# Second-layer projection, norm and gate in the attention loop, and paired 64-row products

## The chip, the cores and the metric

The kernel runs on one core of one Trainium2 chip. The core has five engines that work at the same time, each through its own queue of instructions, and wait for one another on semaphores: TensorE (matrix products and transposes, PE in the profile), VectorE (DVE), ScalarE (ACT), GpSimd (POOL) and SyncE (SP, which here only issues DMA transfers). The metric is the time of one execution in microseconds, lower is better.

## The reference

64 images of 96 by 96 pixels become 36 patches each, with a class token 37 tokens of 192 numbers. Then two transformer layers with 12 heads of 16, the second with a mixture of experts:

```python
h = tokens + positions                                   # (64, 37, 192)
h = h + attention_1(layernorm(h))                        # no output projection
x = layernorm(h)                                         # input of layer two
x = x + proj(attention_2(layernorm(x) * g1 + b1)) + proj_b
xn = layernorm(x) * g2 + b2                              # second norm
logits = xn @ gate_w                                     # (tokens, 8 experts)
# the two best experts of every token, softmax over their two logits
out = h + x + sum over the two of gate * (gelu(xn @ w1 + b1) @ w2 + b2)
```

All is float32 at the interface; the products of the experts are made of float16 high and low parts.

## The kernel before

**Tiles.** Three images make a tile of 111 tokens (`TT`), 22 tiles (`NT`). Tokens lie on partitions, tile after tile, in `h` and `xall`. Tile t uses half t % 2 of the double buffers.

**Stages, in order of time.** (1) Embedding: SP brings two tiles of patches at a time (`load_group`, double buffer, freed by `em_done`), TensorE multiplies them (L343). Between the first groups SP also brings constants and the q/k weights. (2) Attention loop of layer one, `step(t, p)` for each of 22 tiles. (3) The same loop for layer two. (4) A loop over 22 tiles for the output projection: `oproj_t` transposes the attention's result (L518, L519), `oproj` multiplies (L494, L495), VectorE adds (`o_add`, L823) and takes statistics. (5) A loop over 22 tiles for the second norm and the gate: `n_ln` (L686, L846), transposes `n_t` (L528, L529), gate products `n_g` (L535, L536), and the rows of the experts' input split in two float16 parts (ScalarE L1143, POOL L1262 and L1263). (6) Routing on VectorE (from L875) with a few products. (7) The experts: gathers by POOL, products L577 and L590, scatters by POOL. In stages 4 and 5 SP stores the split rows to DRAM for the gathers, and then the residual `h`.

**One step of the attention loop on TensorE**, in the order of its queue: scores of tile t (L402, 12 products with 32 rows each); `attend` for tile t - 1 (L434); `queries` of tile t + 1 (L373 with 128 rows, L375 with 68 rows, for three slots of 128 columns); `max_t`, the transpose of the row maxima (L411); `o_t`, the transposes of the attention's result (L442); `first_keys`; the scores again, transposed (`scores_t`, L418), with the maxima now subtracted; `more_keys`; `values` (L390, L391); `tr`, the transposes of the normed input of tile t + 2 (L367, L368). The 68 rows are the last 64 of the 192 inputs and four constant rows (`AUG`), through which bias, mask and the helper columns come in.

**The other engines in a step.** VectorE: `maxes` (L734, two halves of the score banks), `m_ev` (adds the maxima to q, L728), `take` (division by the sums, L742, L748), `ln` (L686), `k_ev` (copies k out of PSUM, L723), statistics (L669, L678), and in 16 of 22 steps one expert's weights' low parts (`low_w1` L758, `low_w2` L764, `low_bias` L770), after each group's second to fourth step. ScalarE: `o_ev` (L1068), `q_ev` (copies q, L1044), the exponentials (L1073), `v_ev` (L1050), `xt_ev` (two evictions of the transposes, L1056 and L1057, in layer two L1059 and L1060), and the weights' high parts. POOL: `deviation` (L1203, L1205, L1207) and sums of layer one; in layer two's loop it has nothing to do; in stage 4 it makes deviations and adds the residual (L1251).

The order of work is written by hand in each engine's block; nothing is planned by a program. Loops over tiles are hardware loops (`Fori`) of two steps on TensorE, of four on VectorE and ScalarE; the first and last steps are written out.

## Time and profile before

| | us |
|---|---|
| median of 3 runs | 739.29 |
| lowest and highest | 734.67, 745.53 |
| profiled execution, own time | 736.49 |
| its span in the trace | 734.7 |
| TensorE busy in the span | 620.3 (84%) |
| VectorE, POOL, ScalarE busy | 388.5, 311.3, 264.1 |
| mean granted TensorE clock | 0.895 |

The span goes from the first to the last instruction; the own time holds 1.8 us around it. Busy times are sums over instructions, so that of an engine can be high without the engine setting the end. A clock of 1.0 is 2.4 GHz, of 0.5 it is 1.2 GHz.

### The profile page before, as it was taken

How to read it: one execution, taken by the hardware profiler on the slowest of the kernel's cores; microseconds unless marked ns; L12 is line 12 of the kernel's file. 1: busy time of each engine (PE TensorE's matmuls, PEld its weight loads, DVE VectorE, ACT ScalarE, POOL GpSimd, SP SyncE). 2: the span in 40 equal slices, each digit the busy share in tenths (PEclk: the TensorE clock that was granted, in tenths of full speed). 3: DMA queues.
4: the chain of work that ended last, by engine and by line, in shares of the span. 5: the costliest groups of instructions: out<-in, count | busy, mean ns of one | idle time of the engine just before them, and what ended most of it. 6: DMA issues, size and time to landing. Idle time of an engine off the chain costs nothing.

```text
span 734.7 us, 20738 instructions
## 1 busy us (share of the span) xinstructions
PE 620.3 (84%) x7240; PEld 538.8 (73%) x7241; DVE 388.5 (53%) x869; ACT 264.1 (36%) x561; POOL 311.3 (42%) x486
## 2 busy tenths in 40 slices
PE   6598999999997899999998764740699999999981
PEld 5598887878786688888887653640488888888871
DVE  3233457676765245665665355777634545445450
ACT  0000344555543145665664532420043333333310
POOL 1233145455555200000000496424248888888753
PEclk9899999999998589999999795555589999999996
DMA  4636102112020001121100001140013333333322
GB/s 153 181 112 175 25 1 75 54 43 75 15 84 2 0 2 44 43 75 54 43 0 18 19 0 26 49 130 1 22 45 50 59 54 56 60 52 58 54 29 27
DMA packets 29958, 37.87 MB, mean 52 GB/s; under 512 B 3895, under 2 KB 24608, under 8 KB 29927
## 3 DMA queue, kind: packets, MB, share of 16 engines
q1 hardware_dynamic: 19943, 27.24, 12.8%
q0 software_dynamic: 9984, 10.23, 9.3%
q8 instruction: 18, 0.29, 0.2%
q14 instruction: 13, 0.11, 0.0%
HBM read 28.40 MB, written 9.06 MB: 51 GB/s over the span
## 4 chain that ended last, share of the span: by engine, by line
PE 65%; issue 10%; DVE 8%; DMA 7%; POOL 6%; DVEq 1%; POOLq 1%; ACT 1%; SPq 0%; ACTq 0%
PE psum L577 10%; PE psum L373 10%; PE psum L590 8%; PE psum L375 8%; PE psum L343 5%; PE psum L418 5%; PE psum L402 4%; DMA embbuf<-in_x 4%; PE psum L434 4%; DMA out<-wqka,row_of 2%; PE psum L442 2%; POOL out L1298 2%; PE psum L390 2%; PE psum L391 2%; DVE xn L846 2%
## 5 line engine op out<-in xcount | busy, mean ns | idle before, releaser
L373 PE MATMUL psum<-xt_a,wqka 128*128 128x111 f32 x528 | 112.4, 296 | 2.7 <-ACT xt_b L1057 1.8
L1298 POOL DMA_INDIRECT out<-wqka,row_of x52 | 92.1, 1772 | 34.7 <-DVE wqka L994 18.6
L375 PE MATMUL psum<-xt_b,wqkb 68*128 68x111 f32 x528 | 105.2, 282 | 0.0
L373 PEld LDWEIGHTS psum<-xt_a,wqka 128*128 128x128 f32 x528 | 82.5, 197 | 15.0 <-issue 7.4
L375 PEld LDWEIGHTS psum<-xt_b,wqkb 68*128 68x128 f32 x528 | 83.2, 198 | 0.0
L734 DVE TENSOR_REDUCE mx<-psum 111x6 f32<-111x666 f32 x88 | 70.6, 844 | 23.7 <-PE psum L402 23.1
L1073 ACT ACTIVATE ptbuf<-psum 111x666 f32<-111x666 f32 x88 | 59.0, 723 | 61.0 <-PE psum L418 61.0
L1245 POOL TENSOR_SCALAR wqka<-wqka 111x384 f32<-111x384 f32 x1 | 1.2, 1201 | 157.7 <-DMA wqkb<-in_route 157.7
L994 DVE TENSOR_SCALAR wqka<-psum,gate_of 128x192 f32<-128x192 f32 x52 | 19.3, 413 | 88.9 <-DMA out<-wqka,row_of 74.9
L1203 POOL TENSOR_SCALAR vareps<-meanvar 111x1 f32<-111x1 f32 x88 | 25.8, 293 | 91.3 <-DVE meanvar L678 91.2
L343 PE MATMUL psum<-embbuf 128*111 128x192 f32 x264 | 50.0, 355 | 16.5 <-DMA embbuf<-in_x 16.3
L343 PEld LDWEIGHTS psum<-embbuf 128*111 128x111 f32 x264 | 47.8, 195 | 18.0 <-issue 17.5
L577 PE MATMUL psum<-wqka,w1ah 128*128 128x256 f16 x312 | 60.8, 276 | 0.2 <-issue 0.2
L1171 ACT ACTIVATE qxbuf<-psum 128x1536 f32<-128x1536 f32 x26 | 37.7, 1452 | 64.3 <-DVE wqkb L987 35.3
L1207 POOL TENSOR_TENSOR rstd<-vareps,half 111x1 f32 (+1 forms) x88 | 51.2, 582 | 5.6
L723 DVE COPY ktbuf<-psum 128x333 f32<-128x333 f32 x44 | 22.2, 505 | 58.6 <-PE psum L375 58.6
L590 PE MATMUL psum<-w2h,wqkb 128*128 x312 | 51.2, 246 | 0.0
L1164 ACT COPY wqka<-psum 128x768 f16<-128x768 f16 x26 | 20.8, 798 | 84.0 <-PE psum L563 84.0
L402 PE MATMUL psum<-ktbuf,qt 32*111 32x111 f32 x1056 | 38.7, 276 | 6.9 <-issue 6.9
L577 PE MATMUL psum<-xl,w1bl 66*128 66x256 f16 x156 | 43.4, 278 | 0.0
L577 PE MATMUL psum<-wqka,w1bh 128*128 128x256 f16 x156 | 43.2, 277 | 0.0
L577 PE MATMUL psum<-wqka,w1al 128*128 128x256 f16 x156 | 43.1, 276 | 0.0
(179 smaller groups left out, 1392.6 us busy)
## 6 DMA issues: line engine op xcount, KB each, us to landing
embbuf<-in_x SPq DMA_DIRECT2D x11, 666.0 KB, 4.0
embbuf<-in_w SPq DMA_DIRECT2D x24, 192.0 KB, 3.8
embbuf<-in_w SPq DMA_DIRECT2D x8, 576.0 KB, 4.2
embbuf<-in_w SPq DMA_DIRECT2D x8, 384.0 KB, 3.4
xrows<-xall SPq DMA_DIRECT2D x11, 144.0 KB, 1.9
out<-h SPq DMA_DIRECT2D x2, 432.0 KB, 3.6
out<-wqka,row_of POOLq DMA_INDIRECT x52
wqka<-in_wqk_a SPq DMA_DIRECT2D x1, 768.0 KB
```

The costliest lines, as they stand in the source:

```text
L343: last = nc.tensor.matmul(allbanks[6 + j % 2][0:TT, 0:DIM], patches[:, p, j, c, :], wemb[:, c, :], start=(c == 0), stop=(c == KC - 1))
L373: nc.tensor.matmul(ps[:, m * TT:(m + 1) * TT], wqka[:, l, c0:c0 + P], xt_a[:, p, :], start=True, stop=False)
L375: last = nc.tensor.matmul(ps[:, m * TT:(m + 1) * TT], wqkb[0:AUG, l, c0:c0 + P], xt_b[:, p, :], start=False, stop=True)
L402: last = nc.tensor.matmul(s_ps[0:TT, i, m * TT:(m + 1) * TT], qt[r0:r0 + SLOT, p, m, :], kt[r0:r0 + SLOT, p, m, :], start=True, stop=True)
L418: last = nc.tensor.matmul(s_ps[0:TT, i, m * TT:(m + 1) * TT], kt[r0:r0 + SLOT, p, m, :], qt[r0:r0 + SLOT, p, m, :], start=True, stop=True)
L577: last = nc.tensor.matmul(o, w[0:k, bass.ds(w1o + c * P, P)], xx, start=(n == 0), stop=(n == len(terms) - 1))
L590: nc.tensor.matmul(ps_y[:, j * DIM:(j + 1) * DIM], a[:, n:n + P], w[:, bass.ds(w2o + c * DIM, DIM)], start=(c == 0 and j == 0 and a is hh[ ...
L734: last = V.tensor_reduce(mx[:, :].rearrange("p (i c) -> p i c", c=SLOT)[:, i:i + 2, 0:MT], s_ps[0:TT, i:i + 2, 0:MT * TT].rearrange("p i ( ...
L1073: A.activation(pt[:, i:i + 2, :], s_ps[0:TT, i:i + 2, 0:MT * TT], ACT.Exp, scale=HD ** -0.5).then_inc(s["exp"], 1)
L1171: A.activation(h32, psum[:, 3 * p:3 * p + 3, :].rearrange("p b n -> p (b n)"), ACT.Gelu, scale=1.0 / (XS * W1S)).then_inc(gelu, 1)
L1207: pool.tensor_tensor(rstd[:, which, bass.ds(t, 1)], vareps[:, which, p:p + 1], half[:, :], ALU.pow).then_inc(rstd_in[which], 1)
L1298: pool.indirect_dma_start(out, bass.IndirectOffsetOnAxis(ap=row_of[:, a:a + 1], axis=0), yg[:, s_ % 2, j, :], None, bounds_check=last_row, ...
```

## The change

**Pairs.** The inputs are now split as rows 0 to 127 (`xt_a`) and rows 64 to 191 (`xt_c`, a new third eviction). A query is `xt_a` with 128 rows plus the last 64 rows of `xt_c`; a key is `xt_c` with 128 rows plus the first 64 rows of `xt_a`. The two 64-row products then use different halves of TensorE's rows and different banks, one after the other in the queue. Bias, mask and helper columns are no longer rows of the product: they are constants of (128, 333) for q and k (`slot_q`, `slot_k`), added by VectorE when it takes both out of PSUM (`qk_ev`). ScalarE's `q_ev` is gone. The transposes of the input go to the bank of the values, that of the maxima to the bank of the attention's result.

**The second layer's loop.** Step t of layer two also has: transposes of the attention result of tile t - 2 and of the scaled normed rows of tile t - 5 (`post_transposes`), their eviction by ScalarE (`post_ev`), projection of tile t - 2 and gate of tile t - 5 (`post_products`, called in the next step), VectorE's sums, statistics and norm (`post_sums`, `post_norms`, `post_rows`), POOL's deviation, residual, scaling by `ln2w` (was VectorE's L846) and low parts. Five more turns (t = 22 to 26) follow the last step. Stages 4 and 5 are gone. TensorE writes out seven first steps of layer two instead of one. SP brings the projection's weights early, and stores rows and residual chunk by chunk.

```diff
@@ SP
+            for i, dst in enumerate((slot_q, slot_k)):
+                sp.dma_start(dst[:, :, :], slot_in[:, i]).then_inc(slots_in, 16)
             with sp.Fori(4, NG - 1, 2) as g:
...
             for n, (t0, k) in enumerate(CHUNKS):
+                for t in range(t0, t0 + k, 2):
+                    m = min(2, t0 + k - t)
+                    sp.wait_ge(row_split, t + m)
+                    store(xrows, xall, t, m, rows_out)
...
@@ TensorE
+                def first_rows(o, ps, xx, p, l):
+                    for m in range(MT):
                         c0 = (o + m) * P
+                        nc.tensor.matmul(ps[:, m * TT:(m + 1) * TT], wqka[:, l, c0:c0 + P], xx[:, p, :],
+                                         start=(m == 0), stop=False, skip_group_check=True)
...
+                def last_rows(p, l=l, s=s):
+                    for m in range(MT):
+                        nc.tensor.matmul(q_ps[:, m * TT:(m + 1) * TT], wqkb[D1:P, l, m * P:(m + 1) * P],
+                                         xt_c[D1:P, p, :], start=False, stop=True, skip_group_check=True)
+                        last = nc.tensor.matmul(k_ps[:, m * TT:(m + 1) * TT], wqkb[0:D1, l, m * P:(m + 1) * P],
+                                                xt_a[0:D1, p, :], start=False, stop=True, skip_group_check=True)
+                    last.then_inc(s["qk_done"], 1)
...
                 def step(t, p):
                     scores(t, p)
                     if inside(t, -1):
                         attend(t - 1, 1 - p)
+                    if l == 1 and inside(t, -3):
+                        post_products(t - 1)
                     if inside(t, 1):
                         queries(t + 1, 1 - p)
-                    max_t(t)
                     if inside(t, -1):
                         o_t(t - 1)
+                    max_t(t)
                     if inside(t, 1):
-                        first_keys(1 - p)
+                        keys(t + 1, 1 - p)
+                        if l == 1:
+                            last_rows(1 - p)
                     scores_t(t, p)
                     if inside(t, 1):
-                        more_keys(1 - p)
+                        if l == 0:
+                            last_rows(1 - p)
                         values(t + 1, 1 - p)
                     if inside(t, 2):
                         tr(t + 2, p)
+                    if l == 1 and inside(t, -2):
+                        post_transposes(t, p)
@@ VectorE
+                def qk_ev(t, p):
+                    dve.wait_ge(s["qk_done"], t + 1)
+                    for dst, ps, const, done in ((qt, q_ps, slot_q, s["q_ready"]), (kt, k_ps, slot_k, s["k_ready"])):
+                        V.tensor_tensor(dst[:, p, :, :].rearrange("p m t -> p (m t)"), ps[:, 0:MT * TT],
+                                        const[:, l, :], ALU.add).then_inc(done, 1)
...
                 def step(t, p):
                     maxes(t)
+                    if l == 1:
+                        post_sums(t - 1, 1 - p)
                     m_ev(t, p)
                     if inside(t, -1):
-                        take(t - 1)
+                        take(t - 1, 1 - p)
+                    if l == 1:
+                        if inside(t, 1):
+                            qk_ev(t + 1, 1 - p)
+                        if inside(t, 3):
+                            ln(t + 3, 1 - p)
+                        post_norms(t, p)
+                        post_rows(t, p)
+                        return
                     if inside(t, 3):
                         ln(t + 3, 1 - p)
+                    if inside(t, -2):
+                        block_stats(t - 2, p)
                     if inside(t, 1):
-                        k_ev(t + 1, 1 - p)
+                        qk_ev(t + 1, 1 - p)
...
@@ ScalarE
+                def begin(t, p):
                     if inside(t, -1):
                         o_ev(t - 1)
-                    if inside(t, 1):
-                        q_ev(t + 1, 1 - p)
+                    if l == 1 and inside(t, -5):
+                        n_high(t - 5, 1 - p)
+
+                def finish(t, p):
                     exps(t)
                     if inside(t, 1):
                         v_ev(t + 1, 1 - p)
                     if inside(t, 2):
                         xt_ev(t + 2, p)
+                    if l == 1 and inside(t, -2):
+                        post_ev(t)
@@ POOL
+            def second_layer(t, p):
+                deviation(3, t, p)
+                residual(t)
+                if inside(t, -1):
+                    norm_rows(t - 1, 1 - p)
+                if inside(t, -2):
+                    n_low(t - 2, p)
```

## Rows read from the trace of the kernel before

**Rows 1.** Busy time by stretch: columns, engines' busy us, TensorE's clock, DMA share, GB/s.
```profile
76.10:228.00 151.90, 143.78 (x2199) 122.26 (x2198) 101.69 (x234) 75.43 (x166) 72.43 (x150) 1.00 0.14 42
228.00:258.70 30.70, 23.40 (x215) 19.81 (x214) 10.48 (x30) 6.68 (x15) 10.64 (x26) 0.61 0.00 1
258.70:399.20 140.50, 137.95 (x2120) 118.27 (x2119) 81.75 (x154) 80.23 (x160) 0.00 (x0) 0.99 0.12 34
399.20:487.40 88.20, 59.40 (x368) 50.32 (x367) 48.48 (x161) 32.71 (x137) 51.09 (x133) 0.69 0.10 27
```

**Rows 2.** The chain of waits, one step of layer one: start us, us, what.
```profile
133.13 0.78 PE psum L402 x24
...
135.04 0.22 PE psum L375 x2
...
137.01 0.78 PE psum L418 x24
137.79 0.40 PE psum L373 x2
...
139.94 0.59 issue
```

**Rows 3.** Timeline of VectorE, layer one: start us, us, line, operation, tiles, [idle before].
```profile
112.12 1.60 DVE L734 TENSOR_REDUCE mx<-psum 111x6 f32<-111x666 f32 x2
114.25 0.51 DVE L728 TENSOR_TENSOR qt<-psum,qt 128x333 f32<-128x333 f32 x1 [0.52 <-PE psum L411]
...
116.87 0.51 DVE L723 COPY ktbuf<-psum 128x333 f32<-128x333 f32 x1 [1.30 <-PE psum L375]
...
118.61 1.36 DVE L764 SCALAR_TENSOR_TENSOR w2l<-embbuf,w2h 128x1152 f32 x1
119.88 1.60 DVE L734 TENSOR_REDUCE mx<-psum 111x6 f32<-111x666 f32 x2
```

**Rows 4.** Timeline of ScalarE, layer two.
```profile
316.05 0.44 ACT L1059 ACTIVATE xt_a<-psum,lnw 128x111 f32<-128x111 f32 x1
316.40 0.43 ACT L1060 ACTIVATE xt_b<-psum,lnw 64x111 f32<-64x111 f32 x1
...
321.07 1.34 ACT L1073 ACTIVATE ptbuf<-psum 111x666 f32<-111x666 f32 x2 [1.20 <-PE psum L418]
```

**Rows 5.** Timeline of TensorE, in the projection's loop and the gate's.
```profile
416.62 0.49 PE L495 MATMUL psum<-wqkb,xt_b 65*111 65x192 f32 x2
416.95 0.26 PE L518 MATMUL psum<-ident,xn 111*128 111x111 f32 x1
417.05 0.26 PE L519 MATMUL psum<-ident,xn 111*64 111x111 f32 x1
...
455.34 0.41 PE L535 MATMUL psum<-gatew,xt_a 128*111 128x8 f32 x2
455.68 0.54 PE L536 MATMUL psum<-gatew,xt_b 64*111 64x8 f32 x2
456.30 0.45 PE L528 MATMUL psum<-ident,xn 111*128 111x111 f32 x1
```

**Rows 6.** Groups by line, POOL, whole span: busy us, mean ns, idle before.
```profile
L1207 POOL TENSOR_TENSOR rstd<-vareps,half 111x1 f32 (+1 forms) x88 | 51.2, 582 | 5.6
L1203 POOL TENSOR_SCALAR vareps<-meanvar 111x1 f32<-111x1 f32 x88 | 25.8, 293 | 91.3 <-DVE meanvar L678 91.2
L1205 POOL COPY mean<-meanvar 111x1 f32 (+1 forms) x88 | 16.8, 191 | 0.0
L1251 POOL TENSOR_TENSOR h<-h,xall x22 | 13.1, 596 | 0.0
L1263 POOL TENSOR_TENSOR xall<-xn,xall 111x128 f32 x22 | 11.6, 525 | 0.0
```

**Rows 7.** Timeline of POOL, layer one.
```profile
148.51 1.04 POOL L1203 TENSOR_SCALAR vareps<-meanvar 111x1 f32<-111x1 f32 x1
```

**Rows 8.** DMA issues by line: count, KB each, median us to landing.
```profile
embbuf<-in_x SPq DMA_DIRECT2D x11, 666.0 KB, 4.0
```

**Rows 9.** Timeline of TensorE in the embedding, the fifth image group.
```profile
34.64 7.62 PE L343 MATMUL psum<-embbuf 128*111 128x192 f32 x28 [8.36 <-DMA embbuf<-in_x]
```

More of the change, by code:

```diff
@@ L136, in build @@
         onorm = sb("onorm", [TT, DIM])
+        projw, ln2w, ob, yb = (qxbuf[:, i * 2 * DIM:(i + 1) * 2 * DIM].rearrange("p (c d) -> p c d", d=DIM)
+                               for i in range(4))
+        ln2w, ob, yb = ln2w[0:TT], ob[0:TT], yb[0:TT]
+        at_x = 8 * DIM
+        xpost_a = qxbuf[:, at_x:at_x + 2 * TT]
+        xpost_b = qxbuf[0:D1 + 1, at_x + 2 * TT:at_x + 4 * TT]
+        logits = qxbuf[0:TT, at_x + 4 * TT:at_x + 4 * TT + NT * EXPERTS].rearrange("p (t e) -> p t e", e=EXPERTS)
         spare = wqka[:, :, :].rearrange("p l n -> p (l n)")
         NE = NT * EXPERTS
-        first, second, oh, cnt, place, logits = (
-            spare[0:TT, i * NE:(i + 1) * NE].rearrange("p (t e) -> p t e", e=EXPERTS) for i in range(6))
+        first, second, oh, cnt, place = (
+            spare[0:TT, i * NE:(i + 1) * NE].rearrange("p (t e) -> p t e", e=EXPERTS) for i in range(5))
         etf = wva[0:1, :, :].rearrange("p l n -> p (l n)")[:, 0:NS * EXPERTS].rearrange(
@@ L461, in step, with enter @@
                         tr(t + 2, p)
-                if l == 0:
-                    tr(0, 0)
-                    queries(0, 0)
-                    first_keys(0)
-                    more_keys(0)
-                    values(0, 0)
-                tr(1, 1)
-                step(0, 0)
-                with pe.Fori(1, NT - 4, 2) as t:
+                    if l == 1 and inside(t, -2):
+                        post_transposes(t, p)
+                def enter(l, s):
+                    tr(0, 0, s, l)
+                    queries(0, 0, l, s)
+                    keys(0, 0, l)
+                    last_rows(0, l, s)
+                    values(0, 0, l, s)
+                    tr(1, 1, s, l)
+                if l == 0:
+                    enter(0, s)
+                    head = 1
+                else:
+                    pe.wait_ge(late_in, 16 * 5)
+                    pe.wait_ge(proj_in, 16 * 4)
+                    head = 7
+                for t in range(head):
+                    step(t, t % 2)
+                with pe.Fori(head, NT - 4, 2) as t:
                     step(t, 1)
@@ L499, in pair @@
-            def pair(first, second):
-                def two(t):
-                    first(t + 1, 1)
-                    second(t, 0)
-                    first(t + 2, 0)
-                    second(t + 1, 1)
-                first(0, 0)
-                two(0)
-                with pe.Fori(2, NT - 3, 2) as t:
-                    two(t)
-                first(NT - 1, 1)
-                second(NT - 2, 0)
-                second(NT - 1, 1)
-            def oproj_t(t, p):
-                pe.wait_ge(nn, t + 1)
-                if not isinstance(t, int) or t >= 2:
-                    pe.wait_ge(ot_ready, t - 1)
-                nc.tensor.transpose(bank[p][:, 0:TT], xn[:, p, 0:P], ident[0:TT, 0:TT])
-                nc.tensor.transpose(bank[p][0:D1, P:P + TT], xn[:, p, P:DIM], ident[0:TT, 0:TT]).then_inc(ot_done, 1)
@@ L539, in _ @@
-            pair(n_t, n_g)
+                if l == 1:
+                    for t in range(NT, NT + 5):
+                        post_transposes(t, t % 2)
+                        post_products(t)
+            pe.wait_ge(end_in, 16)
             pe.wait_ge(tri_loaded, 16)
@@ L745, in take @@
                         dve.wait_ge(h_in, t)
-                    tile = (onorm[:, :] if l == 0 else
-                            oall[:, bass.ds(t, 1), :].rearrange("p a d -> p (a d)"))
+                    if l == 1 and (not isinstance(t, int) or t >= 2):
+                        dve.wait_ge(post_t, t - 1)
+                    tile = onorm[:, :] if l == 0 else ob[:, p, :]
                     V.tensor_tensor(tile.rearrange("p (h d) -> p h d", d=HD), a_ps[:, :, 0:HD],
@@ L793, in _, with four @@
                 ln(2, 0)
-                k_ev(0, 0)
+                qk_ev(0, 0)
                 if l == 1:
                     block_stats(NT - 1, 1)
-                step(0, 0)
-                for t in range(1, 3):
-                    step(t, t % 2)
-                with dve.Fori(0, LE) as e:
+                def four(e):
                     step(4 * e + 3, 1)
@@ L807, in _ @@
                     low_bias(e + l * LE)
+                for t in range(3):
+                    step(t, t % 2)
+                if l == 1:
+                    four(0)
+                with dve.Fori(l, LE) as e:
+                    four(e)
                 for t in range(4 * LE + 3, NT):
@@ L1251, in residual @@
                 pool.tensor_tensor(hs, hs, xs, ALU.add).then_inc(resd, 1)
-            with pool.Fori(0, NT - 1, 2) as t:
-                for p in range(2):
-                    deviation(3, t + p, p)
-                    residual(t + p)
             def n_low(t, p):
@@ L1303, in _ @@
             pool.wait_ge(cleared, 16)
-            pool.wait_ge(rows_out, 16 * NT)
+            pool.wait_ge(rows_out, 16 * 2 * sum(-(-k // 2) for _, k in CHUNKS))
             gather_x(0)
@@ L1394 @@
         "ident": np.eye(P, dtype=np.float32), "aug": aug,
+        "slots": slots.transpose(1, 2, 0, 3),
         "route": route, "tri": tri, "keep": keep_low,
```

390 lines of the change are left out of this document (195 added, 195 removed).

## The prediction

> **What bounds the kernel now.** I read the busy time by stretch first [rows 1]. In both attention loops TensorE is busy 144 of 151.9 us and 138 of 140.5 us, at the full clock. From 399.2 to 487.4 it is busy 59 of 88.2 us at a mean clock of 0.69, and no engine is busy much more: last step of layer two, then output projection, then second norm with the gate, each a loop of 22 short tiles that wait for one another. That stretch, under attention, is the prize. Second, the chain of waits over one step of layer one [rows 2]: a step is 6.81 us of TensorE (133.13 to 139.94) plus 0.59 us at every second step, the loop's return. Third, VectorE's order in a step [rows 3], because its maxima, its addition and its key eviction lie between TensorE's parts. Last, the prices of what is moved [rows 4 to 7] and the transfers of the first stage [rows 8, 9].
>
> The sum is made against the profiled execution: span 734.7, own time 736.5 us. The median of the three runs, 739.3, lies 2.8 us above it, inside their spread of 10.9.
>
> **Part 1, the paired products.** A product of 128 by 128 by 111 takes 0.22 us whether 128 or 68 rows are used [rows 2]. Now there are 12 a tile (2.64 us): 3 slots, queries and keys, two row parts. After, 6 with 128 rows (1.32) and 6 with 64 rows, query on the upper rows and key on the lower ones, in different PSUM banks. No row shows two halves side by side; the nearest has four quarters: 12 score products (24 records) in 0.78 us, 0.065 each, 3.4 times as dense as the 0.22. Bounds for the six: 0.66 us (full overlap) and 1.32 (none). I take 0.66, since quarters overlap nearly wholly. So -0.66 a tile. But the first full product after the row-quarter products costs 0.40 for 0.22 [rows 2], and the new phase adds one such change of shape: +0.18 in layer one; in layer two it stands before the transposed scores and adds another boundary, for which I take 0.1. The Trainium skill (TensorEngine Tiling, Key Properties) says that a change of tiling mode drains the engine, which speaks against this part; the trace agrees with 0.18 us.
>
> TensorE's step is then 6.81 - 0.66 + 0.18 = 6.33 in layer one, 6.6 with half of 0.59.
>
> **Part 2, who evicts.** ScalarE's copy of q goes. VectorE adds a constant to q and then to k, two operations of 0.51 instead of one, and both wait for the last pair, which in layer one now comes after the transposed scores. Maxima to addition stays 2.13 (112.12 to 114.25); addition to eviction was 2.62 and is 2.40 with 0.66 of products where 0.88 were; the two evictions, 0.42 plus 0.51, a hand-over of 0.14, and 0.88 from the scores' start to the maxima: 6.48. So VectorE's chain, not TensorE's 6.33, sets a plain step. With weight splitting the cycle is 2.13 + 2.40 + 1.50 (eviction to splitting: 1.74 from 116.87 to 118.61 in [rows 3], one statistics pair of 0.66 moved ahead, one eviction of 0.42 more) + the splitting (0.87, 1.27, 1.14): 6.90, 7.30, 7.17. The loop's return lifts the first of them to 7.07. Four steps are 28.1 us. Layer one: 16 x 7.02 + 5 x 6.75 = 146 instead of 151.9 [rows 1]: **-6**. So most of the 0.66 us is lost to the evictions.
>
> **Part 3, start and change of layer.** Two constants of 333 KB each enter SP's queue ahead of the fifth image group, the size of one group of 666 KB (4.0 us to landing, [rows 8]). TensorE already waits 8.36 us for that group [rows 9], and later groups follow from freed buffers, so nothing hides it: **+4.4**, the 4.0 and 0.4 for two more issues on SP; bounds 3 and 6, since that wait may run at another rate than a single group. The projection weights load after the late constants and delay only the first expert's weights: nothing, unless the splitting at step 3 waits, then some 2. Entering layer one: -0.3. Between the layers TensorE runs at a clock of 0.61 [rows 1]; half-clock products cost twice, so two tiles save 1.3 each and lose 1 to evictions: **-1.5** of 30.7.
>
> **Part 4, the moved work.** Per tile, at the full clock: two projection products of 0.33 (416.62 to 416.95), two gate products that took 0.96 together at half clock (455.34 to 456.30, with a short wait), so 0.45; four transposes of 0.1, the start of the second after the first in that stage [rows 5]: 1.5 us. Step of layer two: 6.81 - 0.66 + 0.18 + 0.1 + 1.5 = 7.9, with half of the loop's return 8.1, and 0.1 for some nine more waits in TensorE's queue: 8.2 against 140.5/20 = 7.03. Steps 5 to 20: 16 x 1.17 = 18.7; the four before them, with less of it, +0.3: **+19**.
>
> Does another engine pass 8.2? ScalarE: exponentials 1.34, values, three transposed evictions started 0.35 apart (316.05 to 316.40, [rows 4]), then the new eviction of 0.65, then the projection waits for it. From the end of the transposed scores that is 3.4 us, and from the projection on TensorE back to the same point 4.5: a ring of 7.9. It fits, with 0.3 to spare, the tightest place. VectorE: maxima 1.6, sums 0.45, addition, reciprocal and product, two evictions, norm, statistics, second norm: 6.3 and 0.8 of splitting; its late maxima have 1.2 us of cover, since the projection stands before the maxima's transpose. POOL: deviation 0.29 + 0.19 + 0.58, residual 0.6, scaling twice 0.6, low halves 0.9 [rows 6]: 3.8, hidden. ScalarE's copy of the normed rows stands before its weight conversions and exponentials and waits for POOL; POOL is done about 2.3 into the step, the exponentials are due at 6.2, conversion up to 1.7 between: 1.8 us of slack. SP stores rows between chunks; the gathers need them some 40 us later.
>
> **Part 5, what stays behind.** From the last scores (399.2) to routing (487.4) were 88.2 us. After: the last attention with its projection, 9.6 us. Then five drain turns at half clock. The last tile's chain: division 0.8, two turns of transposes, eviction, products 2.5 each, sum and statistics 1.3. POOL still has its queue of 3.7 a tile, which puts the last deviation at 10.6 and the last scaled rows at 14.6; one more turn and the gate: 16.7. Together 26.3: **-62**. Bounds: 12 (POOL never queues) and 22 (turns of 3.5).
>
> **Sum:** 4.4 - 0.3 - 6 - 1.5 + 19 - 62 = -46.4; 736.5 - 46.4 = **690 us**. Routing and experts keep their instructions.
>
> **Rivals.**
> *The pairs do not overlap.* For: only quarters are seen together. Against: their 3.4. Price 0.66 x 44 = 29, both layers having the pair on their chain: 719. Chance 0.08. Half of that overlap lost (0.33 x 44 = 15): 705, chance 0.07. In the Trainium skill (TensorE: Matmul & The Clock Gate, Measured speedup) four row tiles give 3.07 times; an estimate from that page, the same share for two, is 1.54 times, and the sum would be 699.
> *ScalarE's ring sets layer two.* It has 0.3 us to spare; every further wait on it counts. At 9.2 a step, 20 x 1.0 more: 710. For: ScalarE evicts just before TensorE asks. Chance 0.15.
> *The moved work does not hide at all.* (88.2 - 8.1)/22 = 3.6 us a tile comes back in each step: 10.2 instead of 8.2 would be 730, the full 3.6 on top of 6.8, 733. Against: every term above is shorter. Chance 0.06.
> *Slower.* ScalarE's row copy waits for POOL with the exponentials behind it, and attention for them. It decides once POOL needs over 1.8 us more from the statistics to the scaled rows (2.9 now); with POOL three times as slow, beside a busy VectorE, 4 us a step: 690 + 16 x 4 = 754. For: one operation of POOL with a mean of 0.29 [rows 6] is seen at 1.04 [rows 7]; against: the mean itself. Chance 0.03.
> The forecast itself has 0.61.
>
> **Numbers.** Own range: layer two at 7.8 to 8.6 a step, drain 12 to 22, constants 3 to 6, layer one 140 to 150: 674 to 704. To leave out no more than 2 in 10 it takes in the pair and most of ScalarE's rival: 674 to 719. Two per cent, about what a measurement of this kernel tells from no change, is 15 us. Faster by that: the forecast, the pairs and the ring, 0.91, less 0.04 for both of these together: 0.87. Within: 0.09. Slower: 0.04.
>
> **What would show it.** Layer-one scores start 6.5 to 7.3 us apart, TensorE waiting before them for VectorE's key eviction. Three pairs of 64-row products take 0.7 (right) or 1.3 us. Layer-two scores 8.0 to 8.4 apart; more, with TensorE waiting before the projection for ScalarE's eviction, is the ring. Last scores to first routing operation 26 us. The fifth image group lands 4 to 5 us later. It would be wrong if TensorE's clock fell inside the loops, or if POOL's spans grew.

## The result, and the profile after

The changed kernel takes 0.915 of the time of the kernel before, 95% interval 0.907 to 0.923; this ratio leaves out executions over 1.5% above the fastest of the same kernel. The median of all five is 677.94 us (669.91 to 691.9), against 735.84 in the same series. The profiled execution has a time of 677.94 us and a span of 676.0. Forecast were 690 us and a range from 674 to 719. The direction held, but the gain was larger: 0.915 of 735.84 is 673.3 us, and two more series of the same kernel gave 672.91 and 671.33 us, so its usual time lies just below the range. The step that failed is the start, where the forecast had a loss of 4.1 us and the traces show a gain of 5.5.

Busy time by stretch, after, from layer one's scores(0) to its scores(21), to layer two's scores(1), to its scores(21), to routing; columns as in [rows 1], whose four rows these answer:

```profile
70.60:217.10 146.50, 139.57 (x2202) 119.53 (x2201) 109.33 (x257) 68.08 (x167) 75.79 (x153) 0.94 0.15 44
217.10:247.10 30.00, 21.87 (x214) 17.86 (x214) 10.94 (x30) 6.06 (x14) 10.90 (x24) 0.61 0.00 1
247.10:403.10 156.00, 154.21 (x2323) 136.12 (x2322) 109.59 (x260) 88.04 (x212) 62.48 (x132) 0.99 0.17 46
403.10:429.90 26.80, 17.40 (x166) 13.66 (x165) 9.20 (x32) 7.96 (x26) 18.50 (x45) 0.71 0.19 52
```

Read the first number behind each stretch: 151.9, 30.7, 140.5 and 88.2 us have become 146.5, 30.0, 156.0 and 26.8. TensorE is busy 154.2 of 156.0 us in layer two: the moved work stands in a loop that has hardly a hole left (one of 0.19 us a step remains, below). And the clock of the first stretch is 0.94 where it was 1.00, which matters below. Beside the forecast, with a second profile of the unaltered changed kernel (called `a_ref2` below):

| stretch, us | before | forecast | after | `a_ref2` |
|---|---|---|---|---|
| start to scores(0) | 76.1 | 80.2 | 70.6 | 70.6 |
| layer one | 151.9 | 145.9 | 146.4 | 140.2 |
| change of layer | 30.7 | 29.2 | 30.0 | 28.4 |
| layer two | 140.5 | 159.5 | 156.0 | 156.0 |
| last scores to routing | 88.2 | 26.2 | 26.8 | 26.2 |
| routing and experts | 247.3 | 247.3 | 246.1 | 246.6 |

The fifth image group's start on TensorE, after, answers to [rows 9]:

```profile
29.15 1.29 PE L352 MATMUL psum<-embbuf 128*111 128x192 f32 x3 [3.61 <-DMA embbuf<-in_x]
```

TensorE waits 3.61 us where it waited 8.36, with 666 KB of constants more (and 24 KB of weights less) in the queue ahead of this group.

The paired products in the chain of waits, after, one step of layer one (answers to [rows 2]):

```profile
154.78 0.29 PE psum L403
155.07 0.11 PE psum L403
...
155.52 0.10 PE psum L403
155.63 0.53 PE psum L412 x2
```

Each product leaves two records, and L403 (queries) runs with L405 (keys) beside it. The six products take 154.78 to 155.63, 0.85 us, of which 0.18 is the longer first piece (0.29 for 0.11), the change of shape that the forecast priced at 0.18; the rest is 0.67 against the 0.66 of full overlap.

VectorE, after, the splitting step that answers to [rows 3]:

```profile
144.46 1.60 DVE L757 TENSOR_REDUCE mx<-psum 111x6 f32<-111x666 f32 x2
146.47 0.51 DVE L751 TENSOR_TENSOR qt<-psum,qt 128x333 f32<-128x333 f32 x1 [0.41 <-PE psum L434]
...
148.78 0.51 DVE L746 TENSOR_TENSOR qt<-psum,oall 128x333 f32<-128x333 f32 x1 [0.43 <-PE psum L405]
...
150.22 0.95 DVE L794 SCALAR_TENSOR_TENSOR w1bl<-embbuf,tmp_l 66x768 f32 x1
...
151.36 1.59 DVE L757 TENSOR_REDUCE mx<-psum 111x6 f32<-111x666 f32 x2
```

Maxima to addition is 2.01 us (forecast 2.13), addition to the eviction of q 2.31 (2.40), that eviction to the splitting 1.44 (1.50), the splitting itself 1.14 (1.14).

ScalarE and TensorE, after, one step of layer two (ScalarE answers to [rows 4], TensorE's products to [rows 5]):

```profile
332.47 0.34 ACT L1113 COPY qxbuf<-psum 128x222 f32<-128x222 f32 x1
332.69 0.36 ACT L1114 COPY qxbuf<-psum 64x222 f32<-64x222 f32 x1
```

```profile
331.38 0.89 PE L424 MATMUL psum<-ktbuf,qt 32*111 32x111 f32 x24
332.19 0.79 PE L457 MATMUL psum<-ptbuf,vt 111*32 111x111 f32 x24
333.10 0.58 PE L492 MATMUL psum<-qxbuf 128*111 128x192 f32 x2
333.52 0.49 PE L493 MATMUL psum<-qxbuf 65*111 65x192 f32 x2
333.85 0.27 PE L496 MATMUL psum<-gatew,qxbuf 128*111 128x8 f32 x2
334.05 0.36 PE L498 MATMUL psum<-gatew,qxbuf 64*111 64x8 f32 x2
334.33 0.92 PE L384 MATMUL psum<-xt_a,wqka 128*128 128x111 f32 x6
...
339.36 0.89 PE L424 MATMUL psum<-ktbuf,qt 32*111 32x111 f32 x24
```

One step is 331.38 to 339.36, 7.98 us. Projection and gate products occupy 333.10 to 334.33, 1.23 us. ScalarE's second eviction (L1114) ends at 333.05 and the projection starts at 333.10, for TensorE waits for that eviction. For what it sat idle before the projection (L492, its loading of weights included) between 300 and 395 us is in the trace as (us, times):

```profile
  ACT qxbuf L1114: 4.3, 12
```

That is 0.36 us in each of twelve steps. The chain of waits, after, in the next step runs through ScalarE:

```profile
337.20 0.79 PE psum L441 x24
...
338.02 0.04 ACT ptbuf L1106
...
340.80 0.25 ACT qxbuf L1114
341.05 0.04 issue
341.09 0.58 PE psum L492 x2
```

From one projection to the exponentials on TensorE (333.10 to 338.02) are 4.92 us, from there through ScalarE to the next projection (341.09) 3.07: the ring of 7.98 us is the step. How much TensorE loses by it, the last step shows, where its wait is absent:

```profile
404.07 0.78 PE L457 MATMUL psum<-ptbuf,vt 111*32 111x111 f32 x24
404.79 0.58 PE L492 MATMUL psum<-qxbuf 128*111 128x192 f32 x2
```

From the attention's products to the projection are 0.72 us there and 0.91 in the step above (332.19 to 333.10), so the wait costs the products 0.19 us a step (the 0.36 above is counted on the loading of weights), and TensorE's own work would take some 7.8.

### The profile page after: what moved, and what is told of

It reads as the page before. It is cut to its first block, busy times and chain, and to the rows that moved or that the text cites. A ratio compares the mean times of both kernels' runs of the same rounds, so it can differ in the third digit from the quotient of the medians.

```text
span 676.0 us, 20207 instructions
## 1 busy us (share of the span) xinstructions
PE 587.1 (87%) x7240; PEld 514.2 (76%) x7241; DVE 383.3 (57%) x869; ACT 238.5 (35%) x501; POOL 345.9 (51%) x530
## 4 chain that ended last, share of the span: by engine, by line
PE 46%; DMA 15%; issue 12%; POOL 10%; DVE 9%; ACT 6%; SPq 1%; DVEq 1%; POOLq 0%; ACTq 0%
DMA out<-wqka,row_of 12%; PE psum L384 9%; POOL out L1333 7%; PE psum L403 6%; PE psum L352 5%; PE psum L441 5%; DVE mx L757 3%; PE psum L599 3%; PE psum L424 3%; DMA embbuf<-in_x 2%; PE psum L457 2%; PE psum L465 2%; ACT ptbuf L1106 2%; DVE wqka L1031 2%; PE psum L492 2%
## 5 line engine op out<-in xcount | busy, mean ns | idle before, releaser
L1224 POOL TENSOR_SCALAR vareps<-meanvar 111x1 f32<-111x1 f32 x88 | 32.1, 365 | 165.1 <-DVE meanvar L700 165.1
L599 PE MATMUL psum<-wqka,w1ah 128*128 128x256 f16 x312 | 60.4, 275 | 0.2 <-issue 0.2
L1228 POOL TENSOR_TENSOR rstd<-vareps,half 111x1 f32<-111x1 f32 (+1 forms) x88 | 52.8, 600 | 5.9 <-POOL vareps L1224 1.4
L352 PEld LDWEIGHTS psum<-embbuf 128*111 128x111 f32 x264 | 46.0, 189 | 12.8 <-issue 12.4
L424 PE MATMUL psum<-ktbuf,qt 32*111 32x111 f32 x1056 | 41.8, 283 | 7.1 <-DVE ktbuf L746 3.5
L384 PE MATMUL psum<-xt_a,wqka 128*128 128x111 f32 x264 | 43.4, 304 | 3.2 <-ACT xt_b L1089 2.0
L424 PEld LDWEIGHTS psum<-ktbuf,qt 32*111 32x111 f32 x1056 | 34.7, 183 | 14.9 <-issue 12.0
L1243 POOL TENSOR_TENSOR h<-h,onorm 111x192 f32<-111x192 f32 x22 | 13.3, 604 | 60.9 <-DVE onorm L772 60.9
L405 PE MATMUL psum<-xt_a,wqkb 64*128 64x111 f32 x264 | 43.2, 300 | 0.0
L403 PE MATMUL psum<-oall,wqkb 64*128 64x111 f32 x264 | 43.2, 300 | 0.0
L384 PEld LDWEIGHTS psum<-xt_a,wqka 128*128 128x128 f32 x264 | 35.8, 205 | 8.4 <-issue 4.5
```

The lines of the kernel that those rows point to most:

```text
L352: last = nc.tensor.matmul(allbanks[6 + j % 2][0:TT, 0:DIM], patches[:, p, j, c, :], wemb[:, c, :], start=(c == 0), stop=(c == KC - 1))
L384: nc.tensor.matmul(ps[:, m * TT:(m + 1) * TT], wqka[:, l, c0:c0 + P], xx[:, p, :], start=(m == 0), stop=False, skip_group_check=True)
L403: nc.tensor.matmul(q_ps[:, m * TT:(m + 1) * TT], wqkb[D1:P, l, m * P:(m + 1) * P], xt_c[D1:P, p, :], start=False, stop=True, skip_group_ch ...
L405: last = nc.tensor.matmul(k_ps[:, m * TT:(m + 1) * TT], wqkb[0:D1, l, m * P:(m + 1) * P], xt_a[0:D1, p, :], start=False, stop=True, skip_g ...
L424: last = nc.tensor.matmul(s_ps[0:TT, i, m * TT:(m + 1) * TT], qt[r0:r0 + SLOT, p, m, :], kt[r0:r0 + SLOT, p, m, :], start=True, stop=True)
L599: last = nc.tensor.matmul(o, w[0:k, bass.ds(w1o + c * P, P)], xx, start=(n == 0), stop=(n == len(terms) - 1))
```

## The experiments

The experiments were made in three series, each with its own runs of the kernel before on the same chip (medians 746.16, 747.84 and 737.55 us), so ratios are compared across series and total times only within one. Each label has one trace. The burst is 16 matmuls on the identity (32 records), whose result is not used, with which both kernels end the embedding; "entry" is the stretch from its start to layer one's scores(0).

### The start: what the 68 partitions and the constants cost

**`a_ref`**, the changed kernel unaltered. 

> The changed kernel again, beside the three others, for their differences. Its profiled run had TensorE at half clock from 66 to 87 us, in the first two steps of layer one, which took 9.8 and 9.3 us where later steps take 6.5; I expect this to be chance, so a profile without it would be about 6 us shorter (670) and start layer one's third step 6 us sooner. If it is built in, it shows again in every profile.

Measured: 672.91 us, ratio 0.909 (0.899 to 0.920). Fifth group at 31.37 after a wait of 4.64 us, burst at 62.77, layer one 140.0 us, with first steps of 6.36 and 6.37 us: the slow first steps of the profile after are not built in.

**`b_wide`**, the kernel before with the lower part of the query and key weights on 128 partitions instead of 68, the added rows zero.

```diff
-sp.dma_start(wqkb[0:AUG, :, :], wqk_b.rearrange("l p n -> p l n")).then_inc(wqkv_in, 16)
+sp.dma_start(wqkb[:, :, :], wqk_b.rearrange("l p n -> p l n")).then_inc(wqkv_in, 16)
...
-"wqk_b": qk[:, P:], ...
+"wqk_b": np.pad(qk[:, P:], ((0, 0), (0, P - AUG), (0, 0))), ...
```

> The kernel before, with one thing changed: the second part of the q/k weights goes to all 128 partitions (60 rows of zeros more, 768 KB instead of 408). Theory A (that transfer, over 68 partitions, used only a quarter of the DMA engines, and the image group queued behind it waited): the fifth group's products start 8 to 11 us sooner than at 34.6 though more bytes are moved, and the kernel takes 724 to 729 instead of 736. Theory B (the embedding of the profile after was faster by chance, or through its smaller weight transfer): the fifth group lands 2 us later, 737 or 738.

Measured: fifth group at 29.24 after a wait of 3.41 us, burst at 60.05 instead of 66.34, though the transfer carries 768 KB instead of 408. The group came 5.4 us sooner where 8 to 11 were expected; Theory B had it later. The whole is 737.67 us, ratio 0.997 (0.992 to 1.002), no gain, where 7 to 12 us were expected. Layer one's scores(21) came at 228.38, as before at 228.00: the 6.3 us were given back in the entry (12.0 us for 9.7) and the first two steps (10.4 and 7.4 us), where the granted clock fell (below).

**`a_narrow`**, the changed kernel with its 128-partition transfer cut into 68 and 60 partitions.

```diff
-sp.dma_start(wqkb[:, :, :], wqk_b.rearrange("l p n -> p l n")).then_inc(wqkv_in, 16)
+for r0, r1 in ((0, 68), (68, P)):
+    sp.dma_start(wqkb[r0:r1, :, :], wqk_b.rearrange("l p n -> p l n")[r0:r1]).then_inc(wqkv_in, 16)
```

> The changed kernel, with the same 384 KB of weights brought by two transfers, over partitions 0 to 67 and 68 to 127. Theory A: the first is again on few DMA engines; its 204 KB are half of the kernel before, so the fifth group's products start 3 to 7 us later than at 29.2 and the kernel is 3 to 7 us slower than the changed kernel beside it. Theory B: no change beyond 1 us.

(TensorE's wait for the weights counts one transfer more.) Measured: fifth group at 33.17 after a wait of 7.66 us instead of 4.64 and 3.61, burst at 64.34. The whole, 672.94 us (0.910, 0.907 to 0.912), is the same as `a_ref` within noise, where 3 to 7 us more were expected. Against `a_ref` alone the burst is 1.6 us later, but `a_ref` has the latest start of its kind: the six profiles whose start is that of the changed kernel (after, `a_ref`, `a_ref2`, `a_unpaired`, `a_early`, `a_double`) have waits of 3.05 to 4.64 us and bursts at 59.34 to 62.77, mean 60.4. Against this mean the cut costs 3.9 us.

The DMA columns show the cause. Windows of 2 us with TensorE's busy time: the kernel before, then after, then `a_narrow` (columns: us, TensorE's busy time, clock, DMA share, GB/s):

```profile
28.00:30.00 2.00, 0.00 (x0) 1.00 1.02 250
30.00:32.00 2.00, 0.00 (x0) 0.54 0.48 102
32.00:34.00 2.00, 0.00 (x0) 0.50 0.25 94
34.00:36.00 2.00, 1.36 (x4) 0.50 0.15 61
```

```profile
26.00:28.00 2.00, 0.00 (x0) 1.00 1.03 421
28.00:30.00 2.00, 0.85 (x3) 0.71 0.65 261
30.00:32.00 2.00, 2.00 (x8) 0.50 0.00 0
```

```profile
30.00:32.00 2.00, 0.00 (x0) 0.50 0.48 193
32.00:34.00 2.00, 0.83 (x3) 0.50 0.21 88
```

Before, the last 4 us of the queue run at a share of 0.25 and 0.15 of the sixteen DMA engines, at 94 and 61 GB/s: about four engines are at work and the others idle. What they move then is hardly the weights any more: of the 59 packets of 3,072 bytes (a row of weights) or 5,328 (a row of images) that begin in these 4 us, 57 are of images. They are the image groups' rows on the few engines that had the narrow transfer's weights to move first. After, nothing of the kind, 421 GB/s and then done. With the 68 rows cut off again, the tail of 0.21 at 88 GB/s is back. The Trainium skill (DMA: Bandwidth & Descriptors, How many engines (k)) says that such a transfer uses the largest number of engines, at most 16, that divides its slowest dimension; an estimate from it is 4 engines for 68 rows and 16 for 128, and the trace's 0.25 agrees.

**`a_late`**, the changed kernel with its two new constants (333 KB each) queued behind the other late constants.

```diff
-            for i, dst in enumerate((slot_q, slot_k)):
-                sp.dma_start(dst[:, :, :], slot_in[:, i]).then_inc(slots_in, 16)
             with sp.Fori(4, NG - 1, 2) as g:
 ...
+            for i, dst in enumerate((slot_q, slot_k)):
+                sp.dma_start(dst[:, :, :], slot_in[:, i]).then_inc(slots_in, 16)
```

VectorE's wait for the constants moves too, from ahead of its first norm to ahead of its first addition.

> The changed kernel, with the two transfers of the constants (666 KB) moved from ahead of the fifth image group to behind the last of the late constants. By my prediction's price they cost 4 us in the embedding: the fifth group's products would start at 25 or 26 instead of 29.2, and the kernel be 2 to 4 us faster. If their bytes pass beside others on DMA engines that would idle, it makes no difference. The risk is at the entry of layer one, which now waits for them.

Measured: wait 1.98 us, fifth group at 26.97 (-4.4 on `a_ref`), burst at 57.60 (-5.2). That the constants cost time at the start is so in every comparison, but their price is not fixed by this pair. The same move is in `a_all` and `a_fill2` (below), whose bursts come at 56.80 and 59.79, 4.4 and 1.4 us ahead of `a_ref2` beside them, and the mean of the three, 58.1, is 2.4 us ahead of the mean of the six above. But scores(21) come at 211.60 against 212.22, and the whole is 671.2 us (0.909, 0.902 to 0.916): again the gain is gone, the first step of layer one taking 8.67 us instead of 6.36.

### Layer one and two: does the pair hide, and who sets the step

**`a_unpaired`**, three query products, then three key products.

```diff
     for m in range(MT):
         nc.tensor.matmul(q_ps[...], wqkb[D1:P, l, ...], xt_c[D1:P, p, :], ...)
+    for m in range(MT):
         last = nc.tensor.matmul(k_ps[...], wqkb[0:D1, l, ...], xt_a[0:D1, p, :], ...)
```

> The changed kernel with the six products on 64 contraction rows reordered: three on rows 64 to 127 (queries), then three on rows 0 to 63 (keys), in place of one of each kind in turn. Work and results are the same. Theory (the halves overlap, and TensorE sets the step): only the pair at the seam still overlaps, so four or five product slots of 0.11 us a record, some 0.45 to 0.66 us, come back on every tile. Layer-one steps go from 6.4 - 7.2 to about 7.1 - 7.8, layer two's constant 7.99 to about 8.5 - 8.65: 42 steps, +19 to +28 us in all, ratio to the kernel before 0.935 to 0.95. Rival (the steps are set by the ring through ScalarE and VectorE, and the pairing hides nothing): at most +3 us.

Measured: 688.33 us, ratio 0.936 (0.921 to 0.951); a layer-two step 8.29 us against 7.98, a layer-one step 7.00 against 6.70 (mean of nineteen). The pair is on the path that sets the step in both layers, and its rival, at most +3 us, is out. But the price is 0.30 a step, not 0.45 to 0.66. Timeline of TensorE:

```profile
150.40 0.58 PE L403 MATMUL psum<-oall,wqkb 64*128 64x111 f32 x3
150.72 0.36 PE L406 MATMUL psum<-xt_a,wqkb 64*128 64x111 f32 x1
150.82 0.27 PE L403 MATMUL psum<-oall,wqkb 64*128 64x111 f32 x1
150.92 0.27 PE L406 MATMUL psum<-xt_a,wqkb 64*128 64x111 f32 x1
...
151.14 0.49 PE L406 MATMUL psum<-xt_a,wqkb 64*128 64x111 f32 x3
151.57 0.60 PE L413 MATMUL psum<-wva,oall 128*111 128x204 f32 x2
```

The key products do not wait for the last query product: they begin 0.32 us behind the first, and three of the six records run side by side all the same. From the first product to the values it is 1.17 us against 0.85. In this trace a free half took work from further back in the order, which is why only 0.3 of 0.66 was lost. In the profile as a whole, scores(0) to routing took 365.6 us against 350.9 in `a_ref2`: +14.7, where 19 to 28 were expected.

**`a_double`**, the two products of the output projection issued twice.

```diff
+for _ in range(2):
     nc.tensor.matmul(k_ps[0:TT, 0:DIM], xpost_a[:, 0:TT], projw[:, 0, :], start=True, stop=False)
     last = nc.tensor.matmul(k_ps[0:TT, 0:DIM], xpost_b[:, 0:TT], projw[0:D1 + 1, 1, :], start=False, stop=True)
```

> The changed kernel with the two products of the output projection issued twice in each layer-two step (the second writes the same result again). If TensorE alone sets layer two's 7.99 us step: +0.6 to +0.65 a step over 19 to 20 steps in the layer and over the last three behind it, +12 to +14 us in all, and a step of 8.6. If the ring TensorE - ScalarE eviction - TensorE has a part of the step to itself (slack on TensorE): less than +6. The embedding, layer one and what follows the routing stay.

Measured: 688.32 us, ratio 0.932 (0.919 to 0.945). The layer-two step is 8.63 us, +0.65, the whole length of the added products (341.30 and 342.04 in its timeline are the starts of the first and second pair, 0.74 apart with the change of shape). Layer two from scores(1) to scores(21): 167.7 us against 156.0 in `a_ref2`. This shows that the projection lies on the path that sets the step and that the loop has no slack for it. It does not tell TensorE's own work from the ring through ScalarE, as it was meant to: the added products stand in the ring's part on TensorE as well, so either would give the full +0.65. The chain of waits decides, and here too it runs from ScalarE's eviction (341.01) to the projection (341.30). An edit that lengthens ScalarE's part alone was not run. The drain took 6.2 us more, where I had counted 2. Four added pairs stand there, not three, and three of them run at half clock: 0.65 and three times 1.28 us, 4.5 together. The rest fits the clock's fall, 7 us behind scores(21) here and 12 to 15 in the three unaltered profiles.

**`a_early`**, layer one's pairs ahead of its transposed scores, as layer two has them.

```diff
     if inside(t, 1):
         keys(t + 1, 1 - p)
-        if l == 1:
-            last_rows(1 - p)
+        last_rows(1 - p)
     scores_t(t, p)
     if inside(t, 1):
-        if l == 0:
-            last_rows(1 - p)
         values(t + 1, 1 - p)
```

> The changed kernel with layer one's 64-row products issued ahead of the transposed scores, as layer two already has them. Theory (in layer one TensorE waits ahead of the transposed scores for the maxima, and these 0.85 us fill that wait): a layer-one step 0.1 to 0.4 us shorter, 21 steps, -2 to -8 us. Rival (TensorE does not wait there, the order is indifferent, or the transposed scores come later and VectorE's maxima with them): 0 to +4 us.

Measured: 669.79 us, ratio 0.902 (0.892 to 0.912). The nineteen steps behind the first two take 124.8 us against 127.2 in `a_ref`: each is now 6.56 to 6.60 (the last 6.47), where they ran from 6.23 to 7.26. With the pair gone from between VectorE's addition and its evictions, the chain of waits from 141.8 to 156 us holds nothing but TensorE. A gain of 2.5 us in the trace, at the low end of what was expected, and less than the whole can show.

### The entry: why two gains at the start vanished

In some profiles the first steps of layer one took 8.7 to 10.4 us. Windows of TensorE at the entry, after, where layer one started slowly (columns: us, busy, clock, DMA share, GB/s):

```profile
62.00:66.00 4.00, 2.00 (x18) 1.00 0.89 241
66.00:70.00 4.00, 4.00 (x24) 0.55 0.66 158
70.00:74.00 4.00, 3.85 (x35) 0.50 0.00 0
...
86.00:90.00 4.00, 3.86 (x55) 0.89 0.00 0
```

TensorE is busy 2.00 of the 4 us before the drop: it waits 2.0 us for ScalarE's first activations. Then the clock is 0.50, the lower of its two levels (1.2 instead of 2.4 GHz), for some 20 us, and layer one's first two steps take 9.80 and 9.27 us instead of 6.4. The same wait (1.85 us in the kernel before and `b_wide`) stands in every profile without a fill; of ten, five fell and five did not. What parts them is the clock's earlier course. It also falls in the wait for the fifth group, and how long it stays low there goes roughly with how long that wait is (`a_unpaired` is out of line):

| profile | wait for fifth group | then low for | burst at | fell at the entry |
|---|---|---|---|---|
| before | 8.36 | 10.2 | 66.34 | no |
| `a_narrow` | 7.66 | 10.2 | 64.34 | no |
| `a_ref` | 4.64 | 6.8 | 62.77 | no |
| `a_ref2` | 3.71 | 6.8 | 61.15 | no |
| `a_unpaired` | 3.17 | 6.8 | 59.64 | no |
| after | 3.61 | 3.4 | 59.34 | yes |
| `b_wide` | 3.41 | 3.4 | 60.05 | yes |
| `a_early` | 3.37 | 3.4 | 60.01 | yes |
| `a_double` | 3.05 | 3.4 | 59.61 | yes |
| `a_late` | 1.98 | 3.4 | 57.60 | yes |
| `b_fill`, filled | 3.16 | 3.4 | 58.53 | no |
| `a_fill2`, filled | 2.68 | 3.4 | 59.79 | no |
| `a_all`, filled | 1.99 | not low | 56.80 | no |

All times are us. All five that fell at the entry had been low for 3.4 us before, all five that did not for 6.8 or 10.2. So what shortens the first wait also makes the fall likelier that takes the gain back; why, no run here shows.

**`b_fill`**, `b_wide` with eight matmuls of 0.23 us in that wait.

```diff
 tr(0, 0)
+for _ in range(8):
+    nc.tensor.matmul(s_ps[:, 1, 0:P], ident[:, :], ident[:, :], start=True, stop=True)
 queries(0, 0)
```

> The kernel before with two edits: the lower part of the query and key weights padded with zero rows to 128 partitions (which took 6.3 us off the start of TensorE's burst, given back at layer one's entry, where the granted clock fell to half for some 20 us), and eight more matmuls behind the first tile's transposes, 1.87 us in the 2.1 us in which TensorE waits there for the first activations. If the idle stretch at the entry is what the clock answers to: layer one starts at full clock, its scores(21) come at about 220 to 222 us in place of 228, and the whole is 6 us under the kernel before, ratio 0.99. If the clock falls for another reason: as with the padding alone, ratio 0.995 to 1.0, first steps of 8 to 10 us.

Windows of TensorE in it:

```profile
62.00:66.00 4.00, 3.96 (x36) 1.00 1.00 250
66.00:70.00 4.00, 4.00 (x51) 1.00 0.36 81
```

Measured: scores(0) at 68.24, scores(21) at 219.84, as the first theory had it (220 to 222), against 228.38 in `b_wide`. The whole says nothing, 742.42 us (726.78 to 746.21), where 6 us under the kernel before were expected: in its profiled execution the clock stayed low for 65 us from the change of layer on, and layer two's second to fourth step took 12.3 us each.

**`a_ref2`**, the changed kernel unaltered, beside the next two. 

> The changed kernel, unaltered, beside the next two on one chip. Expected 668 to 676 us. In its profile layer one may start at full or at half clock (both were seen): scores(0) to scores(21) 140 us in the first case, some 146 in the second.

Measured: 671.33 us (668.58 to 674.92), ratio 0.913 (0.908 to 0.918). Layer one started at full clock: 140.2 us.

**`a_all`**: the edits of `a_late` and `a_early`, and the eight matmuls of `b_fill` behind the first tile's transposes. 

> The changed kernel with three edits: the two new constants' transfers behind the other late ones (burst at 57.6 alone), layer one's 64-row products ahead of the transposed scores (steps of 6.57 in place of 6.70 alone), and eight matmuls that fill TensorE's wait of 2.0 us behind the first tile's transposes. If the three add up and the clock stays full at the entry: scores(0) at 67 to 68, scores(21) at 204 to 206, whole 663 to 666 us, 6 to 9 under the unaltered one. If the clock falls at the entry all the same: 669 to 672, no gain beyond its noise.

Measured: 666.32 us (661.62 to 668.58), ratio 0.906 (0.902 to 0.910), 5.0 under `a_ref2` beside it, where 6 to 9 were expected: at the upper edge of the first case, 663 to 666. The three edits are in it together, so it prices none of them alone. In its profile scores(0) come at 66.35, scores(21) at 203.95 (137.6 us), routing at 413.63 against 421.48.

**`a_fill2`**: `a_all` and 29 more matmuls in TensorE's waits at the change of layer, such as these.

```diff
 if l == 0:
+    fill(6, k_ps)
     enter(1, L[1])
 attend(NT - 1, 1)
 ...
 o_t(NT - 1)
+if l == 0:
+    fill(12, s_ps[:, 1, :])
```

> As the last one, and TensorE's waits at the change of layer filled too (29 more matmuls of 0.23 us, each group no longer than the wait that it fills). In the unaltered kernel the granted clock falls to 0.50 at 217 us, in the middle of these waits, and is back at 241. If the waits are what the clock answers to: it stays at 1.0, layer one's scores(21) to layer two's scores(1) take 21 to 24 us in place of 30, whole 655 to 660. If it falls all the same: the fills cost up to their half-clock length where they no longer fit, +1 to +4 us against the last one.

The change of layer in `a_ref2`, then in `a_fill2`:

```profile
212.00:216.00 4.00, 1.98 (x45) 1.00 0.01 4
216.00:220.00 4.00, 2.22 (x9) 0.50 0.00 0
```

```profile
212.00:216.00 4.00, 3.93 (x35) 1.00 0.00 0
216.00:220.00 4.00, 4.00 (x54) 1.00 0.00 0
220.00:224.00 4.00, 3.23 (x42) 1.00 0.02 6
224.00:228.00 4.00, 2.36 (x35) 1.00 0.00 0
228.00:232.00 4.00, 4.00 (x42) 0.57 0.00 0
```

Measured: with the waits filled the clock stays at 1.00 until 228 us, and falls behind the one stretch still half empty (2.36 of 4 us). Scores(21) to layer two's scores(1) take 25.2 us against 28.1 in `a_all`: 3 less, where 21 to 24 us in all were expected, and 655 to 660 for the whole. But of its six times (662.1 to 684.67, median 673.12, ratio 0.905, 0.897 to 0.912) none is below `a_all`'s fastest, so it is no better version as far as these runs tell.

## Why the prediction was right and wrong

**Right: what bounds the kernel.** The tail was the prize and the steps pay for it: 88.2 to 26.8 us (26.3 forecast), against +15.5 in layer two.

**Right: Part 1.** The pairs overlap fully (0.67 us for the six, 0.66 forecast) and the change of shape costs its 0.18. `a_unpaired` shows that both layers wait for them. That rival is out. The 1.54 times that was estimated from the Trainium skill (TensorE: Matmul & The Clock Gate, Measured speedup), with 699 us for the whole, would have made 0.86 us of the six; the trace has 0.67.

**Part 2, mis-sized in layer one.** Forecast were four steps of 28.1 us; with the clock up they are 27.1 (6.60 + 6.52 + 7.20 + 6.76 in `a_ref2`), and layer one is 140.0 and 140.2 us, not 146. The mechanism was the right one, VectorE's cycle with a splitting in three steps of four: 2.01 + 2.31 + 1.44 + 1.14 = 6.90 for the step shown above, against 7.17. Three of its pieces, read or derived from the trace of before, were 0.06 to 0.12 too long, and with VectorE that much earlier some steps are TensorE's own 6.4 to 6.6 and the others up to 7.26. That VectorE's evictions behind the pair make the longer ones, `a_early` confirms: with the pair moved ahead every step from the third on is 6.5 to 6.6. In the profiled execution this stayed unseen, because the half-clock start of layer one added some 6 us (9.80 + 9.27 for twice 6.4): 146.4 looks like a hit and is two errors of opposite sign.

**Part 3, the step that failed.** "Nothing hides it: +4.4." The constants do cost time, by 5.2, 4.4 and 1.4 us in the three comparisons within a series and by 2.4 between the means of three and of six profiles, so 4.4 is likelier too much than too little. What failed is a term that the prediction left out without a reason: the start was to gain nothing. It did not ask what the 8.36 us of wait [rows 9] consisted of. The last 4 of them were what a narrow transfer on 68 partitions had left behind on about four DMA engines, at 94 and 61 GB/s, and the change lays the same weights on 128 partitions as a by-product of the row halves. `b_wide` prices that alone at -6.3 us at the burst, and `b_fill`, with the same padding, has the burst 7.8 us earlier. Forecast +4.1 to scores(0), measured -5.5 in both the profiled run and `a_ref2`: an error of 9.6 us, the greatest of the sum. The change was in the diff (the weights' shape), and the DMA share of that stretch was in the profile; neither entered the sum. With 2.4 for the constants and 6.3 to 7.8 for the padding the burst should come 3.9 to 5.4 us earlier; over the six profiles it came 3.6 to 7.0 earlier, 5.9 in the mean. The two add up as well as starts that differ by 3.4 us from profile to profile can show.

**Part 3, change of layer.** -0.7 and -2.3 for -1.5.

**Part 4, nearly right in size, wrong in what sets the step.** +15.5 for +19: a step of 7.98 instead of 8.2, sixteen times. TensorE's own work is some 7.8 us (7.9 forecast), and the 0.3 added for the loop's return and more waits did not show. What sets the step is the ring through ScalarE, which the prediction had at 7.9 with 0.3 to spare: it is 4.92 + 3.07 = 7.98 us, and TensorE waits 0.19 us in it. So the rival was right about the mechanism and far off in its price (9.2 a step, +20 us). The forecast's sum hardly feels this, because ring and TensorE's own work are 0.2 us apart; but by this chain, though no run tried it, to shorten only TensorE's work outside the ring would gain nothing here.

**Part 5, right.** 26.8 for 26.3, with waits for POOL and half the clock in most of it. `a_double` shows that the projection is on the path there.

**The rivals on POOL** did not come true: ScalarE's row copy (L1119, 334.21) ran long before its next exponentials (338.02).

Sum for the profiled execution, measured less forecast: start -9.6, layer one +0.5, change of layer +0.8, layer two -3.5, tail +0.6, rest -1.2: -12.4, and its span of 676.0 is 12.3 under the 688.3 that 734.7 - 46.4 makes. In `a_ref2` the same terms are -9.6, -5.7, -0.8, -3.5, 0 and -0.7: -20.3 (its span is 20.2 under). So the range's lower end was missed by the start and by layer one together; its own bounds for them, 3 to 6 and 140 to 150, held the second and not the sign of the first. The range was also drawn narrower than its parts: added up straight, the four bounds give some 671 to 707, not 674 to 704. That 671 to 673 would lie inside is luck, since the start's error of 9.6 us is in none of them.

## What to carry to other kernels

Before pricing bytes added to a queue, ask what the wait already there consists of: read DMA share and GB/s in short windows over it, since a share of 0.25 was four engines of sixteen here, which another layout cured although it moved more bytes. List all that a changed layout touches, transfers too, and not only the products it was made for. A gain at the start counts only once the next stage's first steps are read: here the clock's fall at the entry took 6 us back, and one profile hid a mis-sized term behind it. Before calling a busy engine the one that sets a step, ask for the chain of waits in that loop: TensorE was busy 99% of layer two and still waited for ScalarE in each of the twelve steps read. And know how far unaltered profiles differ before pricing an edit by a pair of them: 3.4 us at the start here.

## What the runs showed of the hardware

- Behind a transfer on 68 partitions the queue ended at 94 and 61 GB/s with 0.25 and 0.15 of the DMA engines' time, most of it on rows of the next image groups; the padded one, of 768 KB instead of 408, let the next group start 5.4 us earlier.
- Row halves of 64 overlap fully: six products in 0.67 us, one record every 0.11 us on each half. In `a_unpaired` products on the other half began before those ahead of them in the order had all begun (0.32 us behind the first).
- Behind a wait of TensorE of 2.0 us, with 3.7 us of matmuls ahead of it, the granted clock fell to 0.50 in five of ten profiles: in all five in which it had been low for 3.4 us at the wait for the fifth image group, and in none of the five in which it had been low there for 6.8 or 10.2. In three more, in which matmuls filled that wait, it did not fall; two of these (`b_fill`, `a_fill2`) had the 3.4 us there too. That the wait is what the clock answers to is therefore likely, on two profiles against five, and not shown.
